# Rounded products and two-part rows in the front, and a later state read in the recurrence

## The diff under test

In the front, the weights and the input are rounded to a high part and a low rest, and the projection is three rounded products in place of one in float32. The small projection is turned: its weights are the stationary side, once for four sequences. The normed rows are stored whole, and as two parts in place of three bf16 ones; D is multiplied in during the scan. In the scan, a step's rows take 32 partitions a group (three parts at a spacing of four, the fourth empty) in place of 48, in the rounded float32 type; the state has three buffers; and TensorE reads the state of two steps before, between the first drive and the gate's products. The gate's half of the weights is loaded and split in the projections stage in place of the front.

```diff
@@ front, TensorE
-                for i in range(KC):
-                    mm = pe.matmul(xr_ps[c % 3][:].rearrange("p b t -> p (b t)"), win[:, i, c * P:(c + 1) * P], xT[:, par, i],
-                                   start=False, stop=i == KC - 1)
+                for w, x in ((win[0], x_high), (win[1], x_high), (win[0], x_low)):
+                    for i in range(KC):
+                        mm = pe.matmul(out, w[:, i, c * P:(c + 1) * P], x[:, par, i], start=False, stop=x is x_low and i == KC - 1)
...
+            def turned_projection(quad, p):
+                pe.wait_ge(s["silu_ready"], DC * quad + DC)
+                reached(pe, s["proj_taken"], quad)
+                for c in range(DC):
+                    half = 64 * (c % 2)
+                    mm = pe.matmul(proj_ps[half:half + 64, :], k["wxg"][:, c], xc[:, p, c], start=c < 2, stop=c >= DC - 2)
...
+            def projection(quad):
+                pe.wait_ge(s["projT_taken"], quad + 1)
+                for b in range(4):
+                    mm = pe.matmul(proj_ps[:, b * NP:(b + 1) * NP], projT[:, b * S:(b + 1) * S], k["unfold"][:], start=True, stop=True)
...
-                for c in range(DC):
-                    mm = pe.matmul(proj_ps[:, b, 0:NP], xc[:, p, c, b * S:(b + 1) * S], k["wxg"][:, c],
-                                   start=c == 0, stop=c == DC - 1)
@@ front, VectorE, ScalarE and GpSimd
-            def cut_third(n, quad, p, r):
-                dv.wait_ge(s["part2"], n + 1)
-                nc.vector.tensor_tensor(parts[:, r, 2], rest[:, r % 2], parts[:, r, 1], ALU.subtract).then_inc(s["part3"], 1)
...
-                nc.scalar.activation(parts[:, r, 1], rest[:, r % 2], ACT.Copy).then_inc(s["part2"], 1)
+                nc.scalar.activation(x_high[:, p], x_raw[:, p], ACT.Copy).then_inc(s["x_rounded"], 1)
...
-                if not in_tail:
-                    scaled_rows(pool, nc.gpsimd, n, quad, r)
+                nc.gpsimd.tensor_tensor(x_low[:, p], x_raw[:, p], x_high[:, p].bitcast(F32), ALU.subtract).then_inc(s["x_split"], 1)
@@ scan
-        x_rows = m.sb("x_rows", [ROWS, 2, GP, TB * 512], BF16)
-        b_rows = m.sb("b_rows", [ROWS, 2, GP, TB, P], BF16)
+        x_rows = m.sb("x_rows", [ROWS, 2, TB * 512], F32R)
+        b_rows = m.sb("b_rows", [ROWS, 2, TB, P], F32R)
...
-        state = m.sb("state", [P, 2, GP, DI])
+        state = m.sb("state", [P, 3, GP, DI])
@@ scan, GpSimd
+                nc.gpsimd.tensor_tensor(dx[:, par, u], dx[:, par, u], d_row[:], ALU.mult).then_inc(dx_scaled, 1)
...
-                for g in range(GP):
-                    op = nc.gpsimd.tensor_tensor(b_rows[:, par, g], b_rows[:, par, g], over(mask[:].unsqueeze(1), [ROWS, TB, P]), ALU.mult)
+                op = nc.gpsimd.tensor_tensor(b_rows[:, par], b_rows[:, par].bitcast(F32), over(k["pick_mask"][:].unsqueeze(1), [ROWS, TB, P]), ALU.mult)
@@ scan, TensorE
-                        rows = slice(64 * dh, 64 * dh + KR)
-                        mm = pe.matmul(bx_ps[g][:, dh * 512:(dh + 1) * 512], b_rows[rows, par, g, t], x_rows[rows, par, g, t * 512:(t + 1) * 512],
+                        rows = slice(64 * dh + KR * g, 64 * dh + KR * (g + 1))
+                        mm = pe.matmul(bx_ps[g][:, dh * 512:(dh + 1) * 512], b_rows[rows, par, t], x_rows[rows, par, t * 512:(t + 1) * 512],
...
                     drive(t, 0)
+                    if t > 1:
+                        read(n, par, t - 2)
+                    elif not (first and i == 0):
+                        read(n - 1, 1 - par, TB + t - 2)
                     for part in range(3):
                         gate_part(3 * (TB * (i % 4) + t) + part)
                     drive(t, 1)
-                    if t > 0:
-                        read(n, par, t - 1)
-                    elif not (first and i == 0):
-                        read(n - 1, 1 - par, TB - 1)
@@ scan, VectorE
-                    dv.wait_ge(y_done, TB * n + t + Y_BIAS - 1)
+                    now = TB * n + t
+                    dv.wait_ge(y_done, now + Y_BIAS - 2)
...
+            nc.vector.memset(x_rows[:].bitcast(F32), 0.0).then_inc(cleared, 1)
+            nc.vector.memset(b_rows[:].bitcast(F32), 0.0).then_inc(cleared, 1)
```

More of the change, by code:

```diff
@@ L32 @@
 NTB = S // TB
[L33 to L38, removed]
+WINDOWS = (0, 1, 0)
+B_PARTS = (0, 0, 1)
+SPACING = 4
+KR = SPACING * GB
+ROWS = 4 * KR
 GP = 2
@@ L119, in _ @@
             pe.wait_ge(ones_ready, 1)
-            pe.wait_ge(wx_ready, 2)
+            pe.wait_ge(wx_ready, 3)
             for i, w in enumerate((k["wxg"], wxb)):
                 for c in range(DC):
-                    mm = pe.matmul(fold[:, i], ones[:], w[:, c], start=c == 0, stop=c == DC - 1)
+                    mm = pe.matmul(fold[:, i], ones[:], w[:, c, 0:NP], start=c == 0, stop=c == DC - 1)
             mm.then_inc(fold_ready, 1)
@@ L142, in _ @@
                     nc.vector.tensor_tensor(emb_rest[:, i], rest, emb_parts[:, i], ALU.subtract).then_inc(emb_step, 1)
+            for c in range(KC):
+                dv.wait_ge(win_rounded, c + 1)
+                nc.vector.tensor_tensor(win_low[:, c], win_raw[:, c], win_high[:, c].bitcast(F32), ALU.subtract).then_inc(dve, 1)
             dv.wait_ge(fold_ready, 1)
             nc.vector.tensor_copy(k["fold"][:], fold[:]).then_inc(dve, 1)
+        @block.scalar
+        def _(act):
+            act.wait_ge(win_loaded, 16)
+            for c in range(KC):
+                nc.scalar.activation(win_high[:, c], win_raw[:, c], ACT.Copy).then_inc(win_rounded, 1)
 def front(nc, d, k):
@@ L159, in front @@
         xn = m.sb("xn", [P, 4, DI])
[L160 to L163, removed]
+        high, low = (m.sb(n, [P, 2, DI], F32R) for n in ("high", "low"))
+        rows = m.sb("rows", [P, 2, DI])
         bn = m.sb("bn", [P, 2, 2, 6])
         pause = m.sb("pause", [P, 1])
-        moments = m.sb("moments", [P, 2, 2])
         var = m.sb("var", [P, 2, 1])
-        squares = m.sb("squares", [P, DI])
-        second = xc[:, 1].rearrange("p a n -> p (a n)")
-        w_high, w_low = (k[n][:].rearrange("p c n -> p (c n)") for n in ("w_high", "w_low"))
+        squares = m.sb("squares", [P, DI], BF16)
+        projT = m.sb("projT", [P, 4 * S])
         stats = m.sb("stats", [P, 2, 4, 4])
@@ L173, in front @@
         nat_ps = [m.ps(f"nat_ps{i}", [P, DI]) for i in range(2)]
[L174 to L177, removed]
+        proj_ps = m.ps("proj_ps", [P, 4 * S])
+        names = """consts xr_ready tap_ready conv_step conv_ready silu_ready nat_ready projT_ready projT_taken proj_ready proj_taken
+            mom_step mom_ready rs_ready centred scaled xn_ready high_ready low_ready sq_done taken zeroed x_rounded x_split""".split()
         s = {n: m.cleared_sem(n) for n in names}
-        x_loaded, dx_out = ([m.cleared_sem(f"{n}{i}") for i in range(2)] for n in ("x_loaded", "dx_out"))
-        parts_out = [m.cleared_sem(f"parts_out{i}") for i in range(4)]
+        x_loaded, emb_loaded, parts_out = ([m.cleared_sem(f"{n}{i}") for i in range(2)] for n in ("x_loaded", "emb_loaded", "parts_out"))
+        xn_out = [m.cleared_sem(f"xn_out{i}") for i in range(4)]
         block = ctx.enter_context(nc.Block())
@@ L205, in lagged, with shifted @@
             return 4 * quad + place, quad, p, place
[L207 to L212, removed]
+        def shifted(engine, ops, n, quad, r):
+            engine.wait_ge(s["scaled"], n + 1)
+            ops.tensor_tensor(xn[:, r], xn[:, r], rows[:, 1], ALU.add).then_inc(s["xn_ready"], 1)
         @block.sync
         def _(sp):
-            sp.dma_start(xT[:, 0], d["xT"][0]).then_inc(x_loaded[0], 16)
+            sp.dma_start(x_raw[:, 0], d["xT"][0]).then_inc(x_loaded[0], 16)
             sp.wait_ge(s["zeroed"], 1)
-            sp.dma_start(emb[0:12, 0], d["emb_parts"][0]).then_inc(x_loaded[0], 16)
-            for i, name in enumerate(("ln_g_row", "ln_b_row", "D_row")):
+            sp.dma_start(emb[0:12, 0], d["emb_parts"][0]).then_inc(emb_loaded[0], 16)
+            for i, name in enumerate(("ln_g_row", "ln_b_row")):
                 sp.dma_start(rows[:, i], over(d[name], [P, DI])).then_inc(s["consts"], 16)
-            sp.dma_start(xc[:, 1].rearrange("p (c h) n -> p c (h n)", h=2), d["Win"][:, :, DI:2 * DI]).then_inc(s["second_loaded"], 16)
             def slot(q, par, b, j):
@@ L236, in slot @@
-                    for i in range(3):
-                        row = 3 * GB * (j - 1) + GB * ORDER.index(i) + 4 * par + b
+                    sp.wait_ge(s["low_ready"], n + 1)
+                    for i, part in enumerate((high, low)):
                         for h in range(2):
-                            sp.dma_start(d["xparts"][h, bass.ds(row, 1)].rearrange("o t c -> (o t) c"),
-                                         parts[:, r, i, h * 512:(h + 1) * 512]).then_inc(parts_out[r], 16)
+                            sp.dma_start(d["xparts"][h, i, bass.ds(n, 1)].rearrange("o t c -> (o t) c"),
```

(92 more changed lines are left out.)

183 lines of the change are left out of this document (97 added, 86 removed).

## The program it belongs to

```python
xr, gate = jnp.split(x @ W_in.T, 2, axis=-1)
xr = xr + t_emb[:, None, :]
xc = conv_general_dilated(xr, W_conv, ...) + b_conv       # 4 causal taps a channel
xc = silu(xc)
xn = (xc - mu) / sqrt(var + 1e-05) * ln_g + ln_b          # 1024 channels
Bm, Cm, dt = jnp.split(xn @ W_xproj.T, 3, axis=-1)        # 16 each
Ad = 1.0 + tanh(dt @ W_dt.T + b_dt) * 0.01 * -tanh(A_log)
Bd = Bm * minimum(norm(xn), 1.0)
def step(h, inputs):                                      # 128 steps
    ad, bd, xt, ct = inputs
    h = clip(h * ad[:, :, None] + bd[:, :, None] * xt[:, None, :], -10.0, 10.0)
    return h, einsum('bd,bdh->bh', ct, h)
y = ys + D * xn
x = x + y * silu(gate) @ W_out.T
```

## Baseline

| what | value |
|---|---|
| time, median of 3 runs | 3877.78 us (3877.66 to 3879.21) |
| the profiled execution's own time | 3878.33 us |
| its span | 3876.7 us |
| PE busy | 3647.6 us (94%) |
| DVE busy | 2963.8 us (76%) |
| POOL busy | 1541.6 us (40%) |
| ACT busy | 1396.2 us (36%) |
| stretch 100 to 660 us (front), 560 us | PE 547.3, DVE 515.0, POOL 473.5, ACT 364.1 |
| stretch 1000 to 2000 us (recurrence), 1000 us | PE 1000.0, DVE 999.1, POOL 510.0, ACT 125.4 |

### Its profile

The page is one execution under the profiler, slowest core; times in us unless marked ns, Lnnn a source line. Parts: engine busy times, 40 slices in busy tenths (PEclk is TensorE's granted clock), DMA queues, the critical chain, the costliest instruction groups (busy, mean ns, idle before and its releaser), DMA issues. The chain is left out here.

```text
span 3876.7 us, 64241 instructions
## 1 busy us (share of the span) xinstructions
PE 3647.6 (94%) x22120; PEld 2192.4 (57%) x22120; DVE 2963.8 (76%) x3483; ACT 1396.2 (36%) x3619; POOL 1541.6 (40%) x1323
## 2 busy tenths in 40 slices
PE   8999998469999999999999899979999999999997
PEld 4555555423333333333333688867777777777776
DVE  5999999869999999999998655546565566555654
ACT  3666666301111111111111211215554555555554
POOL 2888888534455554555444400001222222221221
PEclk9999999579999999999999899989999999999999
DMA  3344443468888888888886776652333333232221
GB/s 132 145 150 153 159 151 135 161 139 186 188 199 188 187 189 189 198 185 189 191 187 157 281 250 237 245 170 88 93 93 86 103 87 102 84 100 87 95 74 55
DMA packets 296045, 590.09 MB, mean 152 GB/s; under 512 B 62048, under 2 KB 111824, under 8 KB 277968
## 3 DMA queue, kind: packets, MB, share of 16 engines
q1 hardware_dynamic: 243152, 487.29, 46.3%
q10 hardware_dynamic: 47616, 83.91, 7.2%
q0 software_dynamic: 5120, 16.78, 1.1%
HBM read 400.12 MB, written 187.70 MB: 152 GB/s over the span
## 5 line engine op out<-in xcount | busy, mean ns | idle before, releaser
L874 DVE CUSTOM_DVE_ANT_0 sc_state<-sc_state,sc_bx_ps,sc_kc 128x1024 f32<-128x1024 f32 x1016 | 1285.4, 1338 | 8.4 <-PE sc_bx_ps L803 7.2
L831 PE MATMUL sc_y_ps<-sc_state,sc_c_cols 128*32 128x512 f32 x4088 | 545.2, 605 | 1.1 <-POOL sc_c_cols L773 1.1
L803 PEld LDWEIGHTS sc_bx_ps<-sc_x_rows,sc_b_rows 48*128 48x128 bf16 x2048 | 98.1, 92 | 650.7 <-DVE sc_state L874 384.9
L258 PE MATMUL fr_xr_ps<-fr_xT,win 128*128 128x512 f32 x1024 | 461.5, 593 | 0.0
L803 PE MATMUL sc_bx_ps<-sc_x_rows,sc_b_rows 48*128 48x512 bf16 x2048 | 400.1, 388 | 37.0 <-POOL sc_b_rows L765 32.1
L906 ACT ACTIVATE sc_gate<-sc_gate_ps 128x512 f32<-128x512 f32 x128 | 76.5, 598 | 904.4 <-issue 732.0
L1506 ACT ACTIVATE at_probs<-at_scores,at_less 128x128 f32<-128x128 f32 x1024 | 361.1, 401 | 83.2 <-DVE at_less L1617 83.2
L297 DVE SCALAR_TENSOR_TENSOR fr_conv<-fr_xr_ps,conv_w,fr_conv 128x508 f32<-128x508 f32 (+2 forms) x384 | 284.5, 741 | 74.1 <-ACT fr_conv L354 65.0
L258 PEld LDWEIGHTS fr_xr_ps<-fr_xT,win 128*128 128x128 f32 x1024 | 195.2, 191 | 210.4 <-issue 206.9
L765 POOL TENSOR_TENSOR sc_b_rows<-sc_b_rows,sc_mask 112x1024 bf16<-112x1024 bf16 x128 | 270.8, 2137 | 103.8 <-DMA sc_b_rows<-bparts 103.7
L1250 POOL TENSOR_TENSOR scales<-scales,at_x 128x512 f32<-128x512 f32 x64 | 81.3, 1271 | 501.7 <-DVE scales L1637 501.7
(11 more groups left out here) (259 smaller groups left out, 7200.0 us busy)
## 6 DMA issues: line engine op xcount, KB each, us to landing
sc_x_rows<-xparts SPq DMA_DIRECT2D x384, 256.0 KB, 7.6
xparts<-fr_parts SPq DMA_DIRECT2D x384, 128.0 KB, 1.7
dx<-fr_dx SPq DMA_DIRECT2D x64, 512.0 KB, 2.6
sc_dx<-dx SPq DMA_DIRECT2D x256, 128.0 KB, 9.1
gate<-sc_gate ACTq DMA_DIRECT2D x128, 256.0 KB, 5.3
y<-sc_y ACTq DMA_DIRECT2D x256, 128.0 KB, 3.8
me_y<-y SPq DMA_DIRECT2D x32, 1024.0 KB, 9.4
me_gate<-gate SPq DMA_DIRECT2D x64, 512.0 KB, 7.2
```

The lines of the kernel that those rows point to most:

```text
L258: mm = pe.matmul(xr_ps[c % 3][:].rearrange("p b t -> p (b t)"), win[:, i, c * P:(c + 1) * P], xT[:, par, i], start=False, stop=i == KC - 1)
L803: mm = pe.matmul(bx_ps[g][:, dh * 512:(dh + 1) * 512], b_rows[rows, par, g, t], x_rows[rows, par, g, t * 512:(t + 1) * 512], start=True, s ...
L831: mm = pe.matmul(y_ps[t // 4][rows, :], c_cols[:, at_par, g, t], state[:, t % 2, g, dh * 512:(dh + 1) * 512], start=t % 4 == 0, stop=t % 4 ...
L874: op = nc.vector._custom_dve(bass.dve_ops.TENSOR_ADD_SAT, out=state[:, t % 2, g], in0=over(zero[:], [P, DI]) if n % NTB == 0 and t == 0 el ...
```

## Measured

The edit hardly moved the run time (+0.35%).

The changed kernel took 3892.53 us (median of 6 runs, 3890.77 to 3894.16) beside 3879.27 us for the kernel before (median of 6), a ratio of 1.0035 with a 95% interval of 1.0025 to 1.0046: 13 us slower. The profiled execution took 3892.24 us, its span 3890.6 us, at a granted TensorE clock of 0.973 of full speed (0.972 before).

A forecast was written before the change was run, and what follows sets the result against it. TensorE was taken to bound the front and VectorE the recurrence, where a longer ring with TensorE would then set the step. Sum: 3877.8 - 64 (front) + 106 (recurrence) = 3920 us, range 3830 to 4000.

The forecast's parts named there:

- the front's gain: Front, TensorE the limit: 0.85 us saved on each of 64 slots, 54 us, plus 10 at the tail, 64 in all.
- a rounded product at 0.30 us: Front: 24 rounded products a slot at 0.30 us each replace eight float32 ones of 0.90, 7.2 us either way.
- the small projection: Front: falls from 1.9 us to about 1.1, its weights becoming the stationary side and two halves running side by side.
- The tail behind the last slot: End of the front: 10 us shorter, as VectorE and GpSimd lose work and stay behind TensorE.
- The recurrence, forecast 106 us slower: Recurrence: about 2.7 us a step in place of 2.52, over 512 steps; 106 us slower in the sum.
- a ring: Recurrence: first drive, read, gates, second drive (2.6 us), two additions (2.52) and hand-overs cover two steps, about 2.7 us each.
- The hand-overs between the engines: Recurrence: two waits between TensorE and VectorE in the ring, estimated at 0.2 to 0.5 us together.
- some hundredths: Recurrence: what rounded drives may add, in us a step, to the ring's about 2.7.
- The forecast's way to the other side: Recurrence: read's slack vanishes, hand-overs cost almost nothing, 2.52 us a step stays; about 3815 us; chance of faster 0.32.

## Review

### Why the forecast had the direction and missed the size

The main cause of the outcome: the recurrence grew by 117.6 us, from 1304.4 to 1422.0, and ate the 104.4 us that all ahead of it gave. It grew because VectorE, which had been full at 2.52 us a step, now waits for TensorE: of 600 us of the recurrence it sat idle for 46.0 behind the drives, the products that put a group's rows into PSUM for its additions, and for 0.3 before. Two parts of the change each do that alone. With the rounded drives and the old order of the read the kernel took 3880.0 us, and 3764.4 with the drives in bf16. With the late read ahead of the gate in the kernel before it took 3945.3 us in place of 3879.4. In the recurrence alone the rounded drives cost 106 us (1407.9 us beside 1301.7) and the late read 65 (1369.5 beside 1304.4), and both together 117.6: they overlap, and undoing the read alone gives back only 13 us.

**The forecast was 42 us slower (3920), within 3830 to 4000; it was 13 us slower.** The time lies in the range and the direction is right, but the forecast loss is three times the measured one.

**The step that failed: the front's gain, 64 us.** The forecast priced a rounded product at 0.30 us, from three gate products that took 0.90 us in the recurrence, and so counted 7.2 us a slot (one sequence) for 24 of them, as much as eight float32 ones. But a short group carries a start that a long run pays once: in the recurrence two products take 0.65 us and three 0.89, and in the front twelve take 2.92, of which the last eight 0.23 each. So 24 take 5.8 us, and the two channel blocks of a slot, each with the product that adds the time embedding, went from 7.3 us to 6.0. A slot thus gained 1.62 us (103.9 us over 64 slots) where 0.85 was forecast: about 1.3 in the blocks, forecast at nothing, and 0.7 in the small projection, forecast at 0.8 (its busy time a slot went from 1.9 us to 1.2), less some 0.3 that TensorE now waits for GpSimd's split of the input (20.3 us in all). The tail behind the last slot gave 21.4 us in place of 10. So the front, from its first product to the projections stage, fell from 712.1 to 586.9 us. Against that stand 9.6 us of a later start, as the weights and the first input are split before the first product, and 11.2 us more from the projections stage to the first addition. The clearing of the row tiles, one instruction of 6.88 us, falls in there; how much of the 11.2 it makes was not measured. The net gain was 104.4 us, 40 more than forecast.

**The recurrence, forecast 106 us slower, was 117.6 us slower, but of other parts.** The forecast saw a ring, a loop in which the two engines wait for each other: first drive, read of the state, gate products, second drive and two additions, over two steps. That was right in kind. In the kernel before with the late read alone it is the only limit, and two steps took the 5.29 us that its terms add up to. Two of its terms were mis-sized and cancelled. The hand-overs between the engines were put at 0.2 to 0.5 us together and measured 0.08. The rounded drives were to add "some hundredths"; they add 0.11 us to each drive, and half the ring rose from 2.645 us with bf16 drives to 2.755 with rounded ones. That the sum came within 12 us is thus in part luck.

**What the forecast did not see: the other order would not have been free either.** It put nearly the whole loss down to the place of the read. But its own terms of a step on TensorE in the kernel before (0.32, 0.90, 0.32 and 1.00 us) add up to 2.54, so beside VectorE's 2.52 there was hardly room for longer drives, wherever the read stands. With the rounded drives and the read behind the second drive, TensorE's own sum is 2.74 us a step, back to back, and the kernel gains only 13 us over the changed one. Leaving one of the three gate products out in that order brings it to 3770.5 us, which shows that the sum binds there. With the late read ahead of the gate the rounded drives cost half as much, 52.5 us of the recurrence (1422.0 beside 1369.5) in place of 106: the ring was already longer than VectorE's additions, and it holds two drives in two steps where the sum holds four.

**The forecast's way to the other side** was that the read's time holds slack and VectorE stays full, with only the front's gain left, about 3815 us. Bf16 drives in the old order, with the new front, left the front's gain alone, at 3764 us, but with rounded drives no order that was tried came near it.

**The type of the drive.** The weight loads of the drives, groups of 1200 to 1800 us, first of the changed kernel:

```profile
L820 PEld LDWEIGHTS sc_bx_ps<-sc_x_rows,sc_b_rows 32*128 32x128 f32 x868 | 78.5, 181 | 137.6 <-issue 94.2 <-DVE sc_state L894 42.7
```

and of the kernel before:

```profile
L803 PEld LDWEIGHTS sc_bx_ps<-sc_x_rows,sc_b_rows 48*128 48x128 bf16 x948 | 45.4, 92 | 284.1 <-DVE sc_state L874 176.1 <-issue 105.5 <-DMA sc_x_rows<-xparts 2.5
```

With the changed kernel's rows held in bf16 (and the read as before):

```profile
L823 PEld LDWEIGHTS sc_bx_ps<-sc_x_rows,sc_b_rows 32*128 32x128 bf16 x950 | 44.8, 91 | 285.2 <-DVE sc_state L895 180.5 <-issue 104.6
```

A load of 128 columns takes 181 ns in the rounded type, from 32 rows, and in bf16 92 from 48 rows and 91 from 32: the type makes the difference. The Trainium skill, TensorE: Matmul & The Clock Gate, section "LDWEIGHTS (loading the stationary operand)", says that the load depends on the columns and not on the rows; its formula gives an estimate of 107 ns for 128 columns. That agrees roughly with the bf16 loads here (92 ns) and not with the rounded ones; the measurement decides. The same page, section "Weight-path perf modes — Fast Weight Load (FWL) and DoubleRow", tells of a wider read of weights for types other than 32-bit floats, which fits a ratio of two; no run here turns that read on or off. Whether the longer load is what makes a rounded drive cost 0.43 us apart and 0.31 in a pair is not shown.

### What to carry to other kernels

Price an operation by its cost in the sequence where it will stand: a rounded matmul in a long run of its kind cost 0.23 us, in a group of three 0.30 on average, alone between others 0.42. When two engines hand buffers to each other, compare three figures for a step: each engine's own sum, and the ring of waits, divided by the steps that it spans. Undoing the part that lengthens the ring may only uncover the next of the three, so test each part alone in the old kernel too.

### What the runs showed that was not expected

The hand-over between VectorE and TensorE by a semaphore was 0.04 us each way by the modelled ends, as far as the records show it (a drive started 0.04 us after the end of the addition that it waited for). Two rounded drives back to back took 0.62 us, the same as two bf16 drives back to back in the kernel before with the late read (1502.98 to 1503.60), while apart they took 0.43 us each against 0.32.

Moving one of the three gate products of a step behind the second drive, with no work added, cost 90 us over the kernel. The product that then stands alone takes 0.42 us in place of 0.23, and the two drives that it parts take 0.86 in place of 0.62: about 0.2 us for each group that is broken up.

Three state buffers and a read that is one step later were worth nothing by themselves: 3879.4 us with and 3880.0 without, with rounded drives and the read behind the second drive.
